# Attention kernel: one query product moved to the image's own first step, the last sums checked by signs, the last tile scaled on VectorE

## What was changed

Of the four query and key products of an image, the last (the queries' second half) is made in step 0 of the image itself. The `y` products go to steps 6 and 14, and in the last image to steps 8 and 11; there `finish` of the second tile is in step 9, and an inversion comes one step earlier. The last tile's sums are no longer copied out and checked on GpSimd with the others: ScalarE takes signs of the sums against both bounds and adds them up. The count of good sums is made ahead of the last projection, and VectorE reads the flag before it waits for the root of the variance. At the end VectorE scales the last of the 8 tiles and ScalarE the other 7; the last tile is added and stored in two halves.

```diff
-QK_FIRST = (7, 8, 10, 11)
-QK_LATER = (2, 3, 4, 5)
+QK_FIRST = (7, 8, 10)
+QK_LATER = (3, 4, 5)
 V_FIRST = (12, 13)
-V_LATER = (10, 11)
+V_LATER = (8, 10)
+Y_LATER = (6, 14)
+Y_LAST = (8, 11)
...
             if b:
-                extra[b * STEPS] = ("y", b - 1, 0, y_ready, f - 1)
+
+                extra[b * STEPS] = ("qk", b, 3, qk_by_act, 3 + b * 4)
                 extra[b * STEPS + 1] = ("sums", b - 1, 1, sums_taken, f)
-                extra[b * STEPS + MC] = ("y", b - 1, 1, y_ready, f)
+                for n, g in enumerate(y_steps(b)):
+                    extra[b * STEPS + g] = ("y", b - 1, n, y_ready, f - 1 + n)
...
+        STORES = [(f, slice(0, BANK)) for f in range(last_f)]
+        STORES += [(last_f, slice(i * BANK // 2, (i + 1) * BANK // 2)) for i in range(2)]
...
-            turn_sums(B * NH - 1)
...
             pool.wait_ge(rec_done, last_f)
-            pool.wait_ge(sums_in, B * NH * DMA)
-            nc.gpsimd.tensor_copy(sums_all[:, last_f], sums_c[:, last_f % NH]).then_inc(range_parts, 1)
...
             act.wait_ge(last_sums, 2)
-            nc.scalar.copy(sums[:, LAST_COLS[1]], LAST_SUMS[1]).then_inc(last_sums_second, 1)
+            signs_of(1).then_inc(signs_made, 1)
             act.wait_ge(last_rec, 1)
-            nc.scalar.copy(sums[:, LAST_COLS[0]], LAST_SUMS[0]).then_inc(sums_taken, 1)
-            act.wait_ge(last_sums_second, 1)
+            act.wait_ge(signs_made, 1)
+            signs_of(0).then_inc(signs_made, 1)
+            act.wait_ge(signs_made, 2)
+            nc.scalar.activation(in_range[:, EARLY:], sign_sums[:], ACT.Sign, bias=bounds[:, 2:3]).then_inc(range_last, 1)
             take_y(last_f - 1)
+
+            act.wait_ge(count_done, 1)
+            nc.scalar.activation(bad[:, 0:CHECKS], home("count", 0, 0)[0:1, 0:CHECKS], ACT.Sign, bias=1.0,
+                                 scale=-1.0 / P, accum_out=bad[:, CHECKS:]).then_inc(bad_known, 1)
+            act.wait_ge(bad_known, 1)
+            nc.scalar.activation(with_max[:], bad[:, CHECKS:], ACT.Sign).then_inc(flag_ready, 1)
             act.wait_ge(stats_taken, 1)
             nc.scalar.copy(y_sb[:, last_f, :], home("y", B - 1, 1)).then_inc(y_ready, 1)
...
             act.wait_ge(bn_ready, 1)
-            for f in range(B * NH):
+            for f in range(last_f):
...
             project(last_f - 1)
+
+            pe.wait_ge(range_known, 1)
+            pe.wait_ge(range_last, 1)
+            bank_free("count", 0, 0)
+            nc.tensor.matmul(home("count", 0, 0)[0:1, 0:CHECKS], ones[:, 0:1], in_range[:], start=True,
+                             stop=True).then_inc(count_done, 1)
             bank_free("y", B - 1, 1)
...
-                    if b and b < B - 1 and g == 0:
+                    if b and b < B - 1 and g == 1:
                         normalise(b + 1)
                     if g == STEPS - 1:
                         finish(f)
-                    if b and g == MC - 1:
+                    if b and g == (MC + 1 if b == B - 1 else MC - 1):
                         finish(f - 1)
...
                     if b and g == 3:
-                        y_statistics(f - 2)
                         invert(f - 1)
-                    if b and g == MC + 2:
-                        y_statistics(f - 1)
-                    if g == MC + 3:
+                    if b and g - 1 in y_steps(b):
+                        y_statistics(f - 2 + y_steps(b).index(g - 1))
+                    if g == MC + (2 if b == B - 1 else 3):
                         invert(f)
...
                     dve.wait_ge(gb_in, 2 * DMA)
+
+                    again.append(needs_maxima(dve))
                     dve.wait_ge(bn_pow, 1)
...
-            again = needs_maxima(dve)
-
-            with dve.If(again):
+
+            with dve.If(again[0]):
...
-            for f in range(B * NH):
-                b, n = divmod(f, NH)
-                dve.wait_ge(ybn_ready, f + 1)
-                nc.vector.tensor_tensor(y_sb[:, f, :], y_sb[:, f, :], x_sb[:, 0, b, n * BANK:(n + 1) * BANK], ALU.add)\
+                dve.wait_ge(bn_ready, 2)
+
+            dve.wait_ge(bn_ready, 1)
+            dve.wait_ge(y_ready, last_f + 1)
+            nc.vector.tensor_scalar(y_sb[:, last_f, :], y_sb[:, last_f, :], bn[:, 6:7], bn[:, 7:8], ALU.mult, ALU.add)\
+                .then_inc(dve_scaled, 1)
+            for f, cols in STORES:
+                if f < last_f:
+                    dve.wait_ge(ybn_ready, f + 1)
+                else:
+                    dve.wait_ge(dve_scaled, 1)
+                nc.vector.tensor_tensor(y_sb[:, f, cols], y_sb[:, f, cols], of_x(f, cols), ALU.add)\
                     .then_inc(res_ready, 1)
```

More of the change, by code:

```diff
@@ L89, in conv_attention @@
         sums_c = sb("sums_c", [P, NH, SC])
-        sums_all = sb("sums_all", [P, B * NH, SC])
+        sums_all = sb("sums_all", [P, B * NH - 1, SC])
         rec_c = sb("rec_c", [P, NH, SC])
@@ L97, in conv_attention @@
         rec_last = sb("rec_last", [P, BANK])
-        in_range = sb("in_range", [P, 3, B * NH * SC])
-        bad = sb("bad", [1, B * NH * SC + 1])
+        EARLY = (B * NH - 1) * SC
+        CHECKS = EARLY + 2 * PIECES
+        within = sb("within", [P, 2, EARLY])
+        in_range = sb("in_range", [P, CHECKS])
+        signs = sb("signs", [P, 2, BANK // PIECES])
+        sign_sums = sb("sign_sums", [P, 2 * PIECES])
+        bounds = sb("bounds", [P, 3])
+        bad = sb("bad", [1, CHECKS + 1])
         with_max = sb("with_max", [1, 1], I32)
@@ L146, in conv_attention @@
         last_sums = sem("last_sums")
-        last_sums_second = sem("last_sums_second")
         last_rec = sem("last_rec")
@@ L150, in conv_attention @@
         range_parts = sem("range_parts")
+        bounds_made = sem("bounds_made")
+        signs_made = sem("signs_made")
+        range_last = sem("range_last")
+        dve_scaled = sem("dve_scaled")
         sums_in = sem("sums_in")
@@ L204, in qk_steps, with y_steps @@
             return QK_FIRST if b == 0 else QK_LATER
+        def y_steps(b):
+            return Y_LAST if b == B - 1 else Y_LATER
         def v_steps(b):
@@ L251, in conv_attention @@
                  STEPS + 13: ("means", 2, 0, means_taken, 3),
-                 2 * STEPS + 6: ("means", 2, 1, means_taken, 4)}
+                 2 * STEPS + 7: ("means", 2, 1, means_taken, 4)}
         for b in range(B):
@@ L292, in conv_attention, with of_x @@
         LAST_SUMS = [home("last", 0, i)[:, 0:BANK // PIECES] for i in range(PIECES)]
+        STORES = [(f, slice(0, BANK)) for f in range(last_f)]
+        STORES += [(last_f, slice(i * BANK // 2, (i + 1) * BANK // 2)) for i in range(2)]
+        def of_x(f, cols):
+            b, n = divmod(f, NH)
+            return x_sb[:, 0, b, n * BANK + cols.start:n * BANK + cols.stop]
         @block.sync
@@ L334, in _ @@
                         sp.dma_start(out_d[b, 1], x_sb[:, 1, b]).then_inc(out_sent, DMA)
-            turn_sums(B * NH - 1)
-            for f in range(B * NH):
+            for i, (f, cols) in enumerate(STORES):
                 b, n = divmod(f, NH)
-                sp.wait_ge(res_ready, f + 1)
-                sp.dma_start(out_d[b, 0][:, n * BANK:(n + 1) * BANK], y_sb[:, f, :]).then_inc(out_sent, DMA)
-            sp.wait_ge(out_sent, (B + B * NH) * DMA)
+                sp.wait_ge(res_ready, i + 1)
+                sp.dma_start(out_d[b, 0][:, n * BANK + cols.start:n * BANK + cols.stop], y_sb[:, f, cols])\
+                    .then_inc(out_sent, DMA)
+            sp.wait_ge(out_sent, (B + len(STORES)) * DMA)
         @block.gpsimd
@@ L362, in _ @@
             nc.gpsimd.tensor_tensor(centre[:], ident[:], group_avg[:], ALU.subtract).then_inc(const_made, 1)
+            for value, col in ((-LEAST, 0), (MOST, 1), (0.5 - BANK // PIECES, 2)):
+                nc.gpsimd.memset(bounds[:, col:col + 1], value).then_inc(bounds_made, 1)
             def reciprocal_roots(i):
@@ L373, in _ @@
             pool.wait_ge(rec_done, last_f)
-            pool.wait_ge(sums_in, B * NH * DMA)
-            nc.gpsimd.tensor_copy(sums_all[:, last_f], sums_c[:, last_f % NH]).then_inc(range_parts, 1)
-            pool.wait_ge(range_parts, 1)
             flat = sums_all[:].rearrange("p f e -> p (f e)")
[L378 to L381, removed]
+            nc.gpsimd.tensor_scalar(within[:, 0], flat, LEAST, None, ALU.is_ge).then_inc(range_parts, 1)
+            nc.gpsimd.tensor_scalar(within[:, 1], flat, MOST, None, ALU.is_le).then_inc(range_parts, 1)
+            pool.wait_ge(range_parts, 2)
+            nc.gpsimd.tensor_tensor(in_range[:, 0:EARLY], within[:, 0], within[:, 1], ALU.mult).then_inc(range_known, 1)
             def bn_root(times):
@@ L483, in _ @@
                         take_means(2, 0)
-                    if b == 2 and g == 7:
+                    if b == 2 and g == 8:
                         take_means(2, 1)
@@ L487, in _ @@
                         take_o(f - 1)
-                        take_y(f - 2)
+                        take_qk(b, 3)
```

(27 more changed lines are left out.)

## The computation

```python
xn = _gn(x)                                   # 32 groups of 8 channels
qkv = einsum('oc,bcn->bon', w_qkv, xn[:, :128])
attn = softmax(einsum('bhdn,bhdm->bhnm', q, k) * 32 ** -0.5, axis=-1)
out = einsum('oc,bcn->bon', w_proj, einsum('bhnm,bhdm->bhdn', attn, v))
out = (out - mean(out, (0, 2))) * rsqrt(var(out, (0, 2)) + 1e-5) * gamma + beta
return x + concatenate([out, xn[:, 128:]], axis=1)
```

## Baseline

| | |
|---|---|
| time, median of 3 runs | 196.09 us (195.71 to 196.27) |
| profiled execution: its own time | 195.59 us |
| profiled execution: its span | 193.9 us |
| TensorE matmuls busy | 177.4 us (92%) |
| VectorE busy | 167.3 us (86%) |
| ScalarE busy | 155.7 us (80%) |

### Its profile

One profiled execution on the slowest core, in us unless ns is written; L12 is line 12 of the kernel. 1 busy time (PEld: TensorE's weight loads), 2 busy tenths in 40 slices (PEclk: granted clock), 3 DMA queues, 4 the chain that ended last, 5 costly groups with the idle time before them and its releaser, 6 DMA issues.

```text
span 193.9 us, 5104 instructions
## 1 busy us (share of the span) xinstructions
PE 177.4 (92%) x2172; PEld 51.0 (26%) x2172; DVE 167.3 (86%) x172; ACT 155.7 (80%) x211; POOL 9.0 (5%) x21
## 2 busy tenths in 40 slices
PE   7899999999999999999999999999999989999300
PEld 7734322223322221242222222241121112123100
DVE  2579999879999999597899986899998979997774
ACT  2158889989899898988898988989988997993383
POOL 4100050000000000000000002000000000000400
PEclk9999999999999999999999999999999999999965
DMA  5891000000100010000100010000300012015037
GB/s 158 303 411 54 0 0 3 0 5 13 50 0 5 0 30 29 0 5 5 54 3 2 2 57 0 5 5 28 136 3 2 7 54 112 2 45 231 2 138 300
DMA packets 7155, 10.95 MB, mean 56 GB/s; under 512 B 2780, under 2 KB 3804, under 8 KB 7132
## 3 DMA queue, kind: packets, MB, share of 16 engines
q1 hardware_dynamic: 6412, 10.28, 14.6%
q10 hardware_dynamic: 720, 0.33, 0.7%
HBM read 6.29 MB, written 4.25 MB: 54 GB/s over the span
## 4 chain that ended last, share of the span: by engine, by line
PE 60%; DVE 17%; DMA 10%; issue 7%; ACT 3%; POOL 1%; ACTq 0%; SPq 0%; DVEq 0%; POOLq 0%
PE banks L652 24%; PE banks L668 21%; DVE acc L920 8%; PE banks L587 5%; DMA rec<-rec_d 5%; DVE y_sb L1065 3%; PE banks L612 2%; DMA rec_d<-rec_c 2%; PE banks L679 2%; PE banks L599 2%; PE banks L622 2%; ACT probs L457 2%; DMA x_sb<-in_x 2%; DVE x_sb L894 1%; DVE y_stats L939 1%
## 5 line engine op out<-in xcount | busy, mean ns | idle before, releaser
L457 ACT ACTIVATE probs<-banks 128x1024 f32<-128x1024 f32 (+2 forms) x148 | 125.4, 908 | 18.6 <-PE banks L652 16.6
L920 DVE TENSOR_TENSOR acc<-acc,probs 128x2048 f32<-128x2048 f32 x46 | 105.1, 2285 | 5.8 <-ACT probs L457 5.2
L652 PE MATMUL banks<-qk 32*64 32x512 f32 x1024 | 71.3, 612 | 0.0
L668 PE MATMUL banks<-probs,v_T 128*32 128x512 f32 x512 | 67.7, 604 | 0.0
L652 PEld LDWEIGHTS banks<-qk 32*64 32x64 f32 x1024 | 15.0, 129 | 45.2 <-ACT probs L457 34.9
L668 PEld LDWEIGHTS banks<-probs,v_T 128*32 128x32 f32 x512 | 10.4, 108 | 50.9 <-ACT probs L457 28.4
L920 DVE TENSOR_TENSOR acc<-probs 128x2048 f32<-128x2048 f32 x8 | 18.3, 2284 | 4.2 <-ACT probs L457 4.2
L587 PE MATMUL banks<-xn,w_T 128*32 128x512 f32 x96 | 12.5, 592 | 0.0
L368 POOL TENSOR_TENSOR r<-g_var,half 128x1 f32<-128x1 f32 (+2 forms) x3 | 4.5, 1488 | 112.9 <-DVE g_var L867 112.9
L813 DVE BATCH_NORM_STATS2 stats<-x_sb 128x6 f32<-128x512 f32 x14 | 9.0, 684 | 0.0
L622 PE MATMUL banks<-o_n,w_T 128*32 128x512 f32 x56 | 7.3, 595 | 1.5 <-DVE o_n L934 1.5
(11 more groups left out here) (83 smaller groups left out, 77.4 us busy)
## 6 DMA issues: line engine op xcount, KB each, us to landing
x_sb<-in_x SPq DMA_DIRECT2D x7, 512.0 KB, 6.3
out<-x_sb SPq DMA_DIRECT2D x4, 512.0 KB, 2.7
out<-y_sb SPq DMA_DIRECT2D x8, 256.0 KB, 2.1
rec<-rec_d SPq DMA_DIRECT2D x7, 256.0 KB
x_sb<-in_x ACTq DMA_DIRECT2D x2, 128.0 KB, 3.2
x_sb<-in_x SPq DMA_DIRECT2D x2, 128.0 KB, 3.0
w_rows<-in_L_conv_w_qkv SPq DMA_DIRECT2D x1, 192.0 KB, 3.3
sums_c<-sums SPq DMA_DIRECT2D x8, 8.0 KB
```

The lines of the kernel that those rows point to most:

```text
L457: nc.scalar.activation(probs[:, s % RING, h:h + len(at)], banks[:, at[0]:at[-1] + 1], ACT.Exp, scale=SCALE).then_inc(exp_done, 1)
L652: made = nc.tensor.matmul(banks[wide, into[h]], qk[rows, b % 2, 1, keys], qk[rows, b % 2, 0, n * BANK:(n + 1) * BANK], start=True, stop=True)
L668: made = nc.tensor.matmul(ps_o[rows], v_T[:, b % 2, m, rows], probs[:, s % RING, h], start=(m == 0), stop=(m == MC - 1))
L920: nc.vector.tensor_tensor(acc[:, n], old, probs[:, s % RING], ALU.add).then_inc(add_done, 1)
```

## A guess before measuring

TensorE was taken to set the pace through the images. Gains of 1.2 us up to the last addition, 0.2 for earlier scaling and 0.1 for the last store summed to 1.5 us, giving 194.5 us, range 193.3 to 195.6 us.

## Timing with the edit

The edit saved 1.0% of the run time.

The changed kernel takes 193.71 us (median of 19 executions, 193.28 to 195.53) against 195.98 us for the kernel before, measured beside it (19 executions, 195.30 to 198.22). The ratio is 0.9899, with a 95% interval of 0.9871 to 0.9927: about 1% faster (the quotient of the two medians is 0.988). The executions of each kernel fall into two groups, of the changed kernel 12 at 193.28 to 193.94 us and 7 at 195.11 to 195.53, of the kernel before 14 at 195.30 to 196.33 and 5 at 196.88 to 198.22, so a median or a ratio also moves with how many fall into the upper one.

The account below looks back on a forecast made before the run.

Parts of the forecast that it names:

- earlier images would gain nothing: Images before the last: products only move between steps, their number stays, so no gain was expected there.
- the gain up to the last addition: Last image: 1.2 us, from less TensorE waiting and VectorE's 1.17 us wait filled, against a 0.69 us statistics pass.
- 1.50 us of waiting: Last image: TensorE's waits for VectorE's o_n ahead of both output projections, 0.66 and 0.84 us; up to all would go.
- The reason given for this gain: Last image: projections moved to steps 8 and 11 stand behind an o_n made or nearly made, removing up to 1.50 us.
- the sum behind the last addition: Tail: only 0.2 us from earlier scaling and 0.1 us from the last store were added to the 1.2 us.
- The 0.2 us from an early flag: Tail: ScalarE's scaling starts about 0.4 us sooner with the flag known earlier; 0.2 us counted, as VectorE's scaling might not fit.
- Scaling the last tile on VectorE: Tail: brings little, as the eight additions already run almost without gaps; must fit into 1.40 us of VectorE's idle time.
- The 0.1 us for half a tile in the last store: End of the tail: storing half a tile last gives perhaps 0.1 us, an estimate.

## Afterwards

### Why the prediction was right, and where it was off

The main cause of the measured 2 us is the order of the work around the last image. In the kernel before TensorE, which sets the pace, stood 0.66 and 0.84 us for VectorE's o_n ahead of the last image's two output projections, and VectorE came to the last reciprocals 0.56 us late because it had stood 1.76 us for reciprocals that were on their way through DRAM. With the changed order both waits for o_n are gone. One of 0.50 us for the copy of `o_raw` is new, and the last reciprocals start 1.85 us sooner. The order alone, with the tail as before, took 193.59 us, the changed kernel 193.71, and the kernel before 195.85 to 195.98 us. In the traces the lead over the kernel before is 1.29 us at the last sums, 1.85 at the last reciprocals, 1.60 at the last batch factor, 2.12 at the start of the scaling and 2.0 at the end.

- That earlier images would gain nothing was right: the scores ahead of the last image start 0.81 us sooner and one product of 0.86 us is missing up to there.
- The prediction took 1.2 us as the gain up to the last addition, out of 1.50 us of waiting. At the last sums it is 1.29 us, but that it comes so near is in part luck: by the starts of TensorE's scores the two waits cost 1.91 us together, and the new wait for `o_raw`, which the prediction did not have, took 0.57 us back. The last addition itself came 1.72 us sooner (170.12 against 171.84), and the sums no longer waited for it.
- The reason given for this gain was wrong in part. The prediction had both projections put off to steps 8 and 11, behind an o_n nearly made. With the projections in steps 2 and 8 and o_n in its old place the kernel took 193.26 us, no longer than with them put off. The first wait, 0.66 us, went because a query product, which TensorE makes without a wait, stands in step 0 in place of a projection that hung on an o_n written a moment before. For the second wait putting off is not needed: with that order VectorE has o_n ready when it falls due. What makes it ready was not taken apart in full. Moving the inversion ahead of a statistics pass in the kernel before gave 0.59 us in the trace (ratio 0.9941, 0.9909 to 0.9973), and undoing that beside the query product cost nothing.
- The step that failed is the sum behind the last addition: it went on with a tail unchanged but for 0.3 us. It left out that VectorE's 1.76 us wait for the spread reciprocals stood between that addition and the last reciprocals. Its going put the last reciprocals 0.56 us further ahead than the sums, 1.85 us where the prediction had 1.2. At the last batch factor 0.31 us of that was left, as VectorE then waited 0.51 us for ScalarE's copy of a projection. The prediction's sum was 1.5 us, and 196.09 us less that is 194.6, not the 194.5 it wrote; the traces show 1.29 + 0.31 + 0.52 for the scaling, less about 0.1 behind it: 2.0 us.
- The 0.2 us from an early flag has the right sign, but is not the flag's alone. ScalarE scaled 0.77 us behind the start of the last batch factor, and the prediction put the delay down to loading the flag and the branch, counting 0.2 of the 0.4 us that it saw there. After the change the distance is 0.25 us, 0.52 less. With the new tail and the old order it is 0.25 us too, and that kernel is about 0.4 us faster than the kernel before when the lower and the upper groups of executions are compared each with its like (its ratio of 1.0001, 0.9968 to 1.0033, hides this, as more of its executions fall into the upper group). But with the old check and the new order it is 0.25 us as well, so on top of the new order the early flag gains nothing. What held ScalarE stays open: a fixed time for load and branch does not fit, as the scaling starts 1.26 us behind the flag in the kernel before and 0.97 us behind it with the old check and the new order.
- Scaling the last tile on VectorE changed little, as predicted: it fits into idle time (0.55 us at 182.80 us), and the additions take 5.61 us where they took 5.64.
- The 0.1 us for half a tile in the last store didn't come. From the last addition's end to the span's end it took 2.55 us before (193.9 - 191.35) and 2.70 us after (191.9 - 189.20). The last store's issue ended 0.36 us behind the last addition before (186.43 + 5.28 = 191.71) and 0.69 us behind it after (184.31 + 5.58 = 189.89). The profile's time to landing is 2.1 us for stores of 256 KB and 2.1 us for those of 128 KB. The Trainium skill, "DMA: Bandwidth & Descriptors", section "Anatomy of one DMA — SWDGE (gpsimd) path", gives, for transfers issued by GpSimd, a fixed part of about 2.0 us and a part by bytes; by its fit half a tile would save 0.3 us, an estimate. These stores are issued by SyncE; their 2.1 us is near that fixed part, the part by bytes does not show between these two sizes, and the measurement decides.

Three things stay open. Which part of the new order in the second and third image puts VectorE ahead when the last one begins was not run by itself: VectorE's o_n of step 15 starts 0.89 us behind the start of TensorE's last weighing in the kernel before and 0.35 us behind it in the changed one. The size of the second wait moves with the way through DRAM: 0.84 us in one profile and 0.52 us in another at the same order. And where the inversion was put back behind the statistics pass, with the query product in step 0, that way took 6.78 us, against 8.21 us in the kernel before; by the longer time about 0.5 us of wait would have shown in that trace, an estimate.

### What to carry to other kernels

Where a product hangs on another engine's result, put a product that hangs on nothing recent in its place and the dependent one later; count the gain up to the next engine that waits, and read what that engine itself waited for. When two parts of a change meet on the same stretch of the path, run each alone: here the order alone had the whole gain of about 2 us, and the edits of the tail, worth 0.3 to 0.4 us by themselves, added nothing to it.

### What the runs showed that was not expected

GpSimd's check of the earlier sums became slow when it moved beside VectorE's additions. The timeline of the kernel after, VectorE and GpSimd:

```profile
164.74 0.51 POOL L403 TENSOR_SCALAR within<-sums_all 128x112 f32<-128x112 f32 x1 [44.81 <-DVE rec_c L964]
...
164.98 4.62 DVE L958 TENSOR_TENSOR acc<-acc,probs 128x2048 f32<-128x2048 f32 x2 [0.33 <-ACT probs L482]
165.22 2.41 POOL L404 TENSOR_SCALAR within<-sums_all 128x112 f32<-128x112 f32 x1
...
167.71 2.17 POOL L406 TENSOR_TENSOR in_range<-within 128x112 f32<-128x112 f32 x1
```

The second comparison took 2.41 us where a like one took 0.53 in the kernel before, behind the last addition. It ends 0.3 to 0.4 us after the first of the two additions, and the product behind it 0.3 us after the second. That agrees with the Trainium skill, "SBUF — State Buffer", section "Who interferes with whom": a VectorE operation with two inputs in SBUF and a GpSimd operation that reads there get in each other's way, and the one that issues second waits until the first has finished. With the inversion one step later in the last image the first comparison ran beside an addition and took 2.41 us, and the second, begun between two additions, 0.49. The additions stayed at 2.3 us, and as nothing waited for the check, it cost no time.

The write of the inverted sums to DRAM took 1.44 us at one tile of the kernel before (169.69 to 171.13 us) and 2.90 us at the tile ahead of it (151.19 to 154.09 us), from its issue to that of the read back. At this second place, the eight profiles have 1.81 to 3.62 us. Why was not looked into.
